# One merged order for all samples, with layer one of a sample moved against the layer zero of the next

## The edit

The rounds, their drains and their clearing of semaphores go. All eight samples are written out in one order (the loop is unrolled), and every count of a semaphore runs on over the samples. The place of a slot is now a number on one axis: image of sample s lies from s to s+1, first from s+1.17 to s+2.17, second from s+2.17 to s+3.01. Before, first began at s+1 and second at s+2. The next sample's projections thus lie beside the last part of first and the last of second, and layer one's taps beside the next sample's scores. Waits that the barrier had covered are written out: the tap weights' load waits for the last values of the sample before, tokens_out for the idft_y of the sample before, the zeroing of XD for its last turn, and v of group 0 for a new semaphore image_ready. The reload of R with the next sample's picture (first_read) stays behind xtr, and moves with it.

```diff
-def schedule(conv, first, second):
-    streams = []
-    if conv:
-        streams.append((list(image_slots()), 1.0))
-    if first:
-        streams.append((list(first_slots()), 1.0))
-    if second:
-        streams.append((list(second_slots()), 0.84 if first else 1.0))
...
+FIRST_AT, FIRST_SHARE = 1.17, 1.0
+SECOND_AT, SECOND_SHARE = 2.17, 0.84
+
+def schedule(samples):
+    parts = [(-1.0, 1.0, 0, -1, list(pipeline(*next_image_slots(0))))]
+    for s in range(samples):
+        parts.append((s, 1.0, 0, s, list(image_slots())))
+        parts.append((s + FIRST_AT, FIRST_SHARE, 1, s, list(first_slots())))
+        parts.append((s + SECOND_AT, SECOND_SHARE, 2, s, list(second_slots())))
     order = []
-    for n, (slots, share) in enumerate(streams):
+    for start, share, stream, s, slots in parts:
         total, done = sum(cost for cost, _ in slots), 0.0
         for at, (cost, slot) in enumerate(slots):
-            order.append((share * done / total, n, at, slot))
+            order.append((start + share * done / total, stream, s, at, slot))
             done += cost
-    for _, _, _, slot in sorted(order, key=lambda entry: entry[:3]):
-        yield from slot
+    for _, _, s, _, slot in sorted(order, key=lambda entry: entry[:4]):
+        for step, i in slot:
+            if step not in NEXT:
+                yield step, s, i
+            elif s + 1 < samples:
+                yield step, s + 1, i
...
-            def begin_round():
-                eng.wait_ge(finished, 4)
-                eng.sem_clear(range(finished.num, finished.num + 1))
-                eng.sem_clear(of_round)
-                for name in begin:
-                    eng.sem_inc(begin[name], 1)
...
-                with eng.Fori(0, samples - 3, 1) as b:
-                    round_of(sample=b + 2, after=b + 3, first=True, before=b)
...
+            def taps_load(s, n):
+                earlier = back(s, n, CHUNKS)
+                if earlier:
+                    eng.wait_ge(c_full["a"], image.past("scores", *earlier))
+                if s and n < 2:
+                    eng.wait_ge(c_full["a"], image.past("values", s - 1, UNITS - 1))
...
+            def xd_zero(s, _):
+                if s:
+                    eng.wait_ge(f_full["d"], head.past("turn", s - 1, 13))
...
+            def tokens_out(s, g):
+                eng.wait_ge(f_full["a"], head.past("tokens", s, g))
+                if s:
+                    eng.wait_ge(f_emptied["d"], head.past("idft_y", s - 1, g))
...
-                for step, i in schedule(conv, first, second):
-                    if step in mine:
-                        mine[step](i)
-                eng.drain().then_inc(finished, 1)
+            for step, s, i in steps_of_all:
+                if step in mine:
+                    mine[step](s, i)
+            eng.drain()
```

More of the change, by code:

```diff
@@ L205, in second_slots @@
         (117, 1, "y_store", [0]))
-def image_jobs():
-    engine = dict(v="d", turn_x="a", row_dft="a", project="d", gn0_mean="d", gn0_var="d", row_idft="d", values="a",
+IMAGE_RING = dict(v="d", turn_x="a", row_dft="a", project="d", gn0_mean="d", gn0_var="d", row_idft="d", values="a",
                   proj="d")
[L212 to L219, removed]
@@ L222, in first_jobs @@
[L222 to L234, removed]
@@ L237, in second_jobs @@
[L237 to L245, removed]
-def schedule(conv, first, second):
-    streams = []
-    if conv:
-        streams.append((list(image_slots()), 1.0))
-    if first:
-        streams.append((list(first_slots()), 1.0))
-    if second:
-        streams.append((list(second_slots()), 0.84 if first else 1.0))
-    if not streams:
-        streams.append((list(pipeline(*next_image_slots(0))), 1.0))
+FIRST_RING = dict(gn1_mean="d", gn1_var="d", mlp="d", tokens="a", xt2="a", mix="a", idft_x="a", idft_y="d")
@@ new lines, in image_jobs, with first_jobs @@
+def image_jobs(steps):
+    for step, s, i in steps:
+        if step == "project" and i >= 6:
+            yield IMAGE_RING[step], step, s, i, 2
+        elif step in IMAGE_RING:
+            yield IMAGE_RING[step], step, s, i
+        elif step == "scores" and i % WCHUNK == 0:
+            yield "a", step, s, i // WCHUNK, i // WCHUNK % 2
+def first_jobs(steps):
+    for step, s, i in steps:
+        if step in FIRST_RING:
+            yield FIRST_RING[step], step, s, i
+        elif step in ("hidden", "dft_y", "turn"):
+            yield "a", step, s, 2 * i
+            yield "d", step, s, 2 * i + 1
+        elif step == "dft_x":
+            yield "d", step, s, 2 * i
+            yield "d", step, s, 2 * i + 1
@@ L269, with second_jobs, back @@
+def second_jobs(steps):
+    for step, s, i in steps:
+        if step in SECOND_RING:
+            yield SECOND_RING[step], step, s, i
+        elif (step == "gram" and i == 0) or step == "chain":
+            yield "d", "chain", s, i
+def back(s, n, per, by=2):
+    at = per * s + n - by
+    return divmod(at, per) if at >= 0 else None
 NORM_ORDER = {"first": [(0, g) for g in range(7)], "second": []}
@@ L281, in __init__ @@
         self.banks, self.places, self.order, counts, last = banks, {}, [], {"a": 0, "d": 0}, [None] * len(banks)
-        for engine, stage, i, *fixed in jobs:
+        for engine, stage, s, i, *fixed in jobs:
             counts[engine] += 1
@@ L321, in hybrid_kernel @@
         banks = [ctx.enter_context(nc.psum_tensor(f"bank{i}", [128, 512], F32)) for i in range(8)]
[L323 to L330, removed]
+        steps_of_all = list(schedule(samples))
+        image = Ring(banks[0:3], image_jobs(steps_of_all))
+        head = Ring(banks[3:6], first_jobs(steps_of_all))
+        rear = Ring(banks[6:8], second_jobs(steps_of_all))
         kept_at, kept_n = places(KEPT)
@@ new lines, in first_residual, with scores_store @@
+            def first_residual(s, _):
+                if s == 0:
+                    eng.dma_start(R, x[0, :, :]).then_inc(residual_in, 16)
+            def scores_store(s, n):
+                if n == 0 and s:
+                    eng.wait_ge(scores_in, 192 * s)
+                eng.wait_ge(c_emptied["a"], image.past("scores", s, n))
+                eng.dma_start(scores_hat[WCHUNK * n:WCHUNK * n + WCHUNK].rearrange("f e m q -> m (f e) q"),
+                              SF[n % 2].rearrange("m f e q -> m (f e) q")).then_inc(scores_out[n % 2], 16)
+                if n + 2 < CHUNKS:
+                    taps_load(s, n + 2)
@@ new lines, in row_store @@
+            def row_store(s, g):
+                eng.wait_ge(f_emptied["a"], head.past("dft_y", s, 2 * g))
+                eng.wait_ge(f_emptied["d"], head.past("dft_y", s, 2 * g + 1))
+                if g == 0 and s:
+                    eng.wait_ge(columns_in[1], 16 * s)
+                for xh in range(2):
+                    for ri in range(2):
+                        p, x0 = 64 * xh + KP * ri, XH * xh + 4 * g
+                        eng.dma_start(scratch[x0:x0 + 4, ri].rearrange("x k h c -> k x (h c)"),
+                                      AY[g % 2][p:p + KP].rearrange("k s (x n) -> k (s x) n", n=192)
+                                      ).then_inc(rows_out[g % 2], 16)
@@ L706, in _ @@
+            eng.wait_ge(stored, 16 * samples)
         @block.gpsimd
@@ new lines, in xn_zeros, with qk_zeros @@
+            def xn_zeros(s, _):
+                if s:
+                    eng.wait_ge(c_full["a"], image.past("scores", s - 1, CHUNKS - 1))
+                eng.memset(XN_FLAT, 0.0).then_inc(xn_zero, 1)
+            def qk_zeros(s, _):
+                eng.wait_ge(c_full["d"], image.past("v", s, 7))
+                eng.wait_ge(c_full["a"], image.past("turn_x", s, 6))
+                for q in (QH[0], QL[0], QH[1], QL[1]):
+                    eng.memset(q[:, :, :, 0:3], 0.0)
+                    edge = eng.memset(q[:, :, :, 59:62], 0.0)
+                edge.then_inc(qk_zero, 1)
@@ new lines, in moments @@
+            def moments(s, i):
+                part, at = norm_at(s, i)
+                b = at % 2
+                mean, var = (ln_mean_var[part][:, b, :, v] for v in range(2))
+                scale, shift = (v[part][:, b] for v in (ln_scale, ln_shift))
+                eng.wait_ge(ln_counted[part], at + 1)
+                if at >= 2:
+                    eng.wait_ge(ln_applied[part], at - 1)
+                after(eng.tensor_scalar(scale, var, 1e-5, None, ALU.add))
+                after(eng.tensor_tensor(scale, scale, par("minus_half"), ALU.pow))
+                if i[0] == 2:
+                    after(eng.tensor_scalar(scale, scale, par("rows"), None, ALU.mult))
+                after(eng.tensor_tensor(shift, mean, scale, ALU.mult))
+                eng.tensor_scalar(shift, shift, -1.0, None, ALU.mult).then_inc(ln_moments[part], 1)
@@ L1115, in _, with room, pixel_values @@
-            rounds(eng, round_of)
+            eng.wait_ge(begin["pe"], 1)
+            def room(ring, emptied, stage, s, i):
+                earlier = ring.before(stage, s, i)
```

(162 more changed lines are left out.)

1483 lines of the change are left out of this document (616 added, 867 removed).

## What the kernel has to compute

```python
# x: (8, 96, 56, 56) fp32
x = x + L0(_gn(x))   # 7x7 local attention: qkv projection, a 7x7 convolution of q and k gives 49 scores
                     # a pixel and head, softmax over the 49, weighted sum of v, projection
x = x + L1(_gn(x))   # per sample: 3x3 depthwise convolution, its nine weights a channel from a small MLP
t = tokens(x)        # (8, 3136, 96)
t = t + L2_attn(_ln_t(t))  # linear, relu, 2-D FFT, diagonal complex product, relu, inverse FFT, linear
t = t + L2_ffn(_ln_t(t))   # 96 -> 384 -> 96, rounded to 8-bit floats (5, 2) at the products
t = t + L3_attn(_ln_t(t))  # attention without a softmax, 6 heads
t = t + L3_ffn(_ln_t(t))   # as L2_ffn, other weights
```

## Baseline

| | |
|---|---|
| time, median of 3 | 3332.42 us (3323.1 to 3335.54) |
| the profiled execution | 3321.52 us, its span 3319.4 us |
| PE busy | 2372.8 us (71%), 18252 matmuls |
| DVE busy | 1674.5 us (50%) |
| ACT busy | 1468.4 us (44%) |
| POOL busy | 958.8 us (29%) |
| mean granted TensorE clock | 0.829 |
| DMA | 402.48 MB, mean 121 GB/s |

### Profiler output for the unedited kernel

One profiled execution on the slowest core, in us unless ns is written; L12 is line 12 of the kernel. 1 busy time (PEld: TensorE's weight loads), 2 busy tenths in 40 slices (PEclk: granted clock), 3 DMA queues, 4 the chain that ended last, 5 costly groups with the idle time before them and its releaser, 6 DMA issues. The chain is left out here.

```text
span 3319.4 us, 51540 instructions
## 1 busy us (share of the span) xinstructions
PE 2372.8 (71%) x18252; PEld 1732.9 (52%) x18252; DVE 1674.5 (50%) x4566; ACT 1468.4 (44%) x3111; POOL 958.8 (29%) x1511
## 2 busy tenths in 40 slices
PE   5464576687778777887777777877788777737756
PEld 1063265456655565655654665556565565415624
DVE  7611251456356554647364735655464736473543
ACT  6520113324455354625453445534463545345645
POOL 0000001005321353216221632135321622173143
PEclk9997778887879788978888888978888888857755
DMA  2346636752565266443655256525644366402100
GB/s 99 129 118 138 182 116 140 185 172 63 134 162 164 72 156 143 141 135 102 124 164 165 67 134 162 164 71 152 146 137 141 104 126 174 146 1 64 41 1 15
DMA packets 318728, 402.48 MB, mean 121 GB/s; under 512 B 242270, under 2 KB 283500, under 8 KB 289084
## 3 DMA queue, kind: packets, MB, share of 16 engines
q1 hardware_dynamic: 318460, 399.01, 44.7%
HBM read 323.42 MB, written 75.50 MB: 120 GB/s over the span
## 5 line engine op out<-in xcount | busy, mean ns | idle before, releaser
L890 PE MATMUL bank<-arena 128*98 128x168 f16 x5040 | 466.0, 255 | 176.9 <-DMA arena<-taps_hat 72.4
L890 PEld LDWEIGHTS bank<-arena 128*98 128x98 f16 x5040 | 441.1, 137 | 200.5 <-issue 118.0
L911 PE MATMUL bank<-arena 128*32 128x224 f32 (+1 forms) x3264 | 361.1, 488 | 161.3 <-DMA arena<-bands 161.3
L911 PEld LDWEIGHTS bank<-arena 128*32 128x32 f32 x3264 | 175.4, 131 | 355.1 <-issue 349.8
L789 POOL CAST arena<-arena 128x512 fp8e5<-128x512 f16 x336 | 252.1, 762 | 334.9 <-DVE arena L1672 334.4
L1303 ACT ACTIVATE arena<-bank 128x512 f16<-128x512 f32 x336 | 194.6, 594 | 241.0 <-PE bank L1051 162.5
L1223 ACT ACTIVATE arena<-arena,second_ln_shift,second_ln_scale 128x96 fp8e5<-128x96 f32 (+1 forms) x672 | 257.5, 458 | 60.9 <-POOL second_ln_shift L777 60.8
L1582 DVE SCALAR_TENSOR_TENSOR arena<-arena,taps 96x3136 f32<-96x3136 f32 x72 | 249.6, 3467 | 0.2
L773 POOL TENSOR_TENSOR second_ln_scale<-second_ln_scale,kept 128x4 f32<-128x4 f32 x168 | 224.2, 1334 | 14.0
L1182 ACT ACTIVATE arena<-bank 96x224 f32<-96x224 f32 x112 | 39.3, 351 | 424.9 <-PE bank L911 424.9
L1051 PE MATMUL bank<-arena,ff_w1q 96*128 96x512 fp8e5 x336 | 143.3, 454 | 116.1 <-ACT arena L1295 90.1
(11 more groups left out here) (197 smaller groups left out, 5016.4 us busy)
## 6 DMA issues: line engine op xcount, KB each, us to landing
arena<-bands SPq DMA_DIRECT2D x112, 1344.0 KB, 6.1
arena<-taps_hat SPq DMA_DIRECT2D x80, 1029.0 KB, 7.0
scratch<-arena SPq DMA_DIRECT2D x224, 96.0 KB, 2.5
arena<-x_in SPq DMA_DIRECT2D x17, 1176.0 KB, 10.4
scores_hat<-arena SPq DMA_DIRECT2D x80, 192.9 KB
arena<-dft_x_in SPq DMA_DIRECT2D x56, 196.0 KB, 2.9
arena<-idft_x_in SPq DMA_DIRECT2D x56, 196.0 KB, 4.5
arena<-scratch SPq DMA_DIRECT2D x8, 1344.0 KB, 8.1
```

What stands on the lines that cost most here:

```text
L890: mm = eng.matmul(bank[0:2 * TAPS, 168 * i:168 * i + 168], WF[n % 2][:, low, i, ky, :], q[g % 2][:, at, :, ky:ky + H], start=(ky == 0 and ...
L911: mm = eng.matmul(bank[32 * h:32 * h + 32, 112 * i:112 * (i + n)], VT[:, PB * u + w - 1, 32 * h:32 * h + 32], BAND[u % 2][:, at:at + (n - ...
```

## Expected

No engine is full; the in-order streams' waits for each other bound a round. From 3332 us, 120 (six rounds at 20) and 15 for other barriers go off, 25 for the tail comes on: 3222, predicted as 3225, range 3120 to 3320.

## Measured

Faster: a run takes 1.1% less time than it did.

The changed kernel takes 3293.28 us (median of five runs, 3280.86 to 3301.97), the kernel before 3332.42 us in the same comparison (3319.48 to 3337.54). The ratio is 0.9892 with a 95% interval of 0.9856 to 0.9928: faster by 1.1%, where 3.2% was forecast. The profiled executions have spans of 3319.4 and 3278.9 us, 40.5 us apart.

A forecast was written before the change was run, and what follows sets the result against it.

The forecast's parts named there:

- the term that was held for the small one: At the start of each round: removing the barrier with its refill gives another 5 us or so a round.
- The barriers outside the six full rounds: Outside the six full rounds: removing the other barriers was to save 15 us in all.
- The move was put at some 15 us a round: In the projections: moving taps, statistics and image out was to save some 15 to 20 us a round.
- what the taps do to the scores: Under the scores: they get back some of the projections' saving, since their low parts are made on DVE too; unsized.
- where the forecast had them: Layer one's nine taps, 31 us of DVE a sample, were taken to lie in the stretch of projections.
- The premise that they would leave a crowded part for a free one: Taps leave a stretch with DVE at 17.20 of 20 us for the scores, where DVE has 4.56.
- The tail came out as forecast: After the last values, 430 us before: the end of the preceding sample's first is pushed in, adding some 25 us.
- The strongest way to end slower: Taps delay projections and scores, R's reload comes late: seven samples cost 7 us more each, giving 3400 us; slower had 0.10.

## Afterwards

### Why the prediction was right in its direction and wrong in its size

**The main cause of the measured gain is the barrier, not the move.** With the barriers gone and layer one left where it was, the kernel took 0.9816 of the time before (0.9789 to 0.9842). With layer one and everything behind it moved by 0.17 of a round as well, which is the whole change, it took 0.9892 (0.9856 to 0.9928). So the removal of the barriers, with the hardware loop that they closed, brought 1.8%, and the move took 0.8% back. The forecast was 3225 us with a range of 3120 to 3320; measured were 3293.28 us. The time lies in the range, but the gain is 39 us where 107 were forecast. That the kernel got faster at all is due to the term that was held for the small one.

**The barrier was sized too small.** It was put at some 5 us a round. With it alone removed the round fell from 360.5 to 350.8 us, by 9.7. Of these 4.4 lie between the last banded values and the next sample's first v matmul, where TensorE had sat 4.30 us at its queue, and 3.5 in the projections behind it, whose first eight matmuls took 2.00 us after the barrier, at a granted clock of 0.50, and 1.13 without it. The barriers outside the six full rounds were put at 15 us; with the barriers alone removed the front of the kernel, up to the v of sample 2, fell by 19.3 us and the tail by 2.3.

**The move was put at some 15 us a round and brought 0.5.** This is the step that failed: 15 to 20 us were to leave the projections, the scores to take a little back, and a round to be 20 us shorter in all, with 5 of it from the barrier. The projections did shrink as forecast, from 46.5 to 29.4 us, and the scores, which were expected to get longer, shrank too, from 107.4 to 89.4. But of what arrives elsewhere the forecast asked only what the taps do to the scores, and not where the rest of the moved stream lands. The banded values grew from 155.3 to 174.7 us and the wait between scores and softmax from 15.0 to 22.8, and the sum of a round with the move (350.3) is the one without it (350.8). In the round of image sample 4 the move lowered TensorE's busy time from 276.8 to 268.8 us: the projections' own matmuls took 29.3 us instead of 38.3, and the granted clock of their part rose from 0.77 to 1.00. It raised the idle time from 77.1 to 82.7. Half the move (0.09 of a round) did bring something: the round was 343.9 us and TensorE's idle time 69.2.

**The 0.8% that the move took back is the tail.** Against the kernel with the barriers alone removed, the changed one has a tail longer by 37.6 us (459.0 against 421.4), a last sample longer by 3.6 up to its last banded values, and is 7.1 us shorter before it: together 34 us, as between the spans (3278.9 and 3244.7).

**Why the values grew.** The work came to them. In the stream of layer one and L2_attn the tokens, hidden and dft_y steps follow the taps. In a round of the kernel before, the groups of TensorE from 1301 to 1464 us, which are the values, hold nearly nothing of the dft_y and hidden steps, 28 and 56 matmuls a sample (line, shapes, count, busy, mean ns, idle before):

```profile
L980 PE MATMUL bank<-arena,kept 128*128 128x384 f32 x4 | 1.5, 493 | 0.0
...
L972 PE MATMUL bank<-w1a,arena 97*128 97x192 f32 x2 | 0.5, 326 | 0.0
```

In the changed kernel, from 1239 to 1421 us, they hold most of them:

```profile
L934 PE MATMUL bank<-w1a,arena 97*128 97x192 f32 x48 | 11.3, 389 | 1.2 <-ACT arena L1194 1.2
L942 PE MATMUL bank<-arena,kept 128*128 128x384 f32 x24 | 10.0, 544 | 0.0
```

That is 19.3 us more of TensorE in a stretch that grew by 19.4 in the mean. These matmuls had filled the scores and the wait behind them. With half the move, 24 hidden and 16 dft_y matmuls of a round's lay in the values, and the stretch was 162.2 us in the mean, between the two. The stretch was not slowed by its own band loads, the transfers that bring the softmax's result back for the values: in the same windows TensorE's wait for them is 3.1 us after and 13.7 before.

**Why the wait behind the scores grew.** The scores of a sample go to DRAM and come back before the first row_idft, and TensorE has all streams in one order, so that a row_idft that waits holds every stream. Before, the last scores group was evicted at once (timeline; start, duration):

```profile
1255.46 1.71 PE L890 MATMUL bank<-arena 128*98 128x168 f16 x21
...
1258.46 0.67 ACT L1172 ACTIVATE arena<-bank,descale 98x504 f32<-98x504 f32 x1
...
1271.85 1.32 PE L900 MATMUL bank<-arena,kept 121*112 121x294 f32 x2 [4.93 <-DMA arena<-scores_hat]
```

In the changed kernel the taps are still running at that point, and the eviction stands in ScalarE's order behind a normalization of the second stream that waits for GpSimd:

```profile
1537.86 1.71 PE L852 MATMUL bank<-arena 128*98 128x168 f16 x21
...
1541.95 3.47 DVE L1544 SCALAR_TENSOR_TENSOR arena<-arena,taps 96x3136 f32<-96x3136 f32 x1
1542.26 4.07 POOL L739 TENSOR_TENSOR second_ln_scale<-second_ln_scale,kept 128x4 f32<-128x4 f32 x1
...
1547.36 1.54 ACT L1185 ACTIVATE arena<-arena,second_ln_shift,second_ln_scale 128x96 f32<-128x96 f32 x4 [3.10 <-POOL second_ln_shift L743]
...
1548.81 0.66 ACT L1128 ACTIVATE arena<-bank,descale 98x504 f32<-98x504 f32 x1
...
1562.62 1.32 PE L862 MATMUL bank<-arena,kept 121*112 121x294 f32 x2 [8.75 <-DMA arena<-scores_hat]
```

From the eviction to the first row_idft it is 13.4 us before and 13.8 after, so the trip through DRAM is the same. The eviction comes 9.2 us after the last scores matmul (1539.57 to 1548.81) instead of 1.3. With eight of the nine taps shortened to one row the eviction came 2.5 us after the last scores and the wait fell from 22.8 to 16.5 us, which shows that the taps hold it. Meanwhile layer one, whose matmuls had filled this wait, has nothing for TensorE yet: 18.5 us of 50.4 busy, against 30.5 of 45.0 before. The short taps didn't mend that (18.9 of 43.2 busy): layer one's first matmuls stand behind the first row_idft in the one order (1564.70 us after 1562.62 in the changed kernel), so they wait for the transfer too. When the move was halved, the wait was 15.7 us, TensorE had 31.7 of 50.1 there, and the whole kernel took 0.9704 of the time before.

**The taps were not where the forecast had them.** It took the window from 1160 to 1180 us of the kernel before, with 17.20 us of VectorE, for the projections. The first scores matmul of that round starts at 1151.0 and the taps run from 1134.2 to 1198.5, so they lay for the most part beside the scores already. With the barriers gone and the taps shortened where they had always been, the scores fell by 12.1 us and the projections by 0.6. The taps cost the round 13.8 us there and 12.5 us at the new place. The premise that they would leave a crowded part for a free one was wrong.

**The tail came out as forecast, but larger.** The last part of the preceding sample's L2_attn falls behind the last values, for 25 us by the forecast; the tail grew from 423.7 to 459.0 us, by 35.3. With the last three samples drawn together it was 426.6, but the rounds and the last sample before it grew by 25.2 us and the kernel took 0.991 of the time before. Leaving the move out gave 421.4 with rounds no longer than with it, so the longer tail is the price of starting everything behind layer zero later, and drawing in the end alone does not win it back. In the sum the front of the kernel, samples 0 and 1 up to the v of sample 2, brought 23.8 us (741.35 to 717.52), the five rounds between the v of samples 2 and 7 brought 5 x 10.2 = 51, the last sample 1.0, and the tail took 35.3: 40.5 us, as in the spans.

**The strongest way to end slower did not happen.** It had the taps on VectorE hold up the projections and the scores, and the reload of the residual R come late for the projection's add, at 7 us a sample. The scores got shorter by 18 us, and the add waited for its matmul alone, 29.4 us in the whole kernel against 27.8 before, never for a transfer. What this way had right is the direction of one price: taps beside the end of the scores held the last eviction.

### What to carry to other kernels

Split a change that does two things before you size it, since here one half brought 1.8% and the other took 0.8% back. When work is moved in a software pipeline, follow it to the place where it arrives: count which matmuls fill each wait today, above all the wait of an in-order queue for a trip through DRAM, and keep that filler there. Count what a later start adds to the tail. And try a part of the move: half of it gave 0.9704 of the time before, the whole 0.9892. Find the stage that a window belongs to by the first start of a stage's own instruction, not by how busy the engines look.

### What the runs showed of the hardware that was not expected

A GpSimd instruction on four numbers a partition can take about four times as long while a long VectorE instruction runs beside it. The layer norm's power on GpSimd in the changed kernel (durations min, median, max):

```profile
L739 POOL TENSOR_TENSOR second_ln_scale<-second_ln_scale,kept x168: 1037/1038/4072, 765.7 to 3255.1; 128x4 f32<-128x4 f32 x168
L742 POOL TENSOR_TENSOR second_ln_shift<-second_ln_mean_var,second_ln_scale x168: 200/201/3192, 766.8 to 3256.2; 128x4 f32<-128x4 f32 x168
```

and with eight of nine taps on one row, the median tap 265 ns instead of 3474:

```profile
L739 POOL TENSOR_TENSOR second_ln_scale<-second_ln_scale,kept x168: 1037/1038/1199, 764.5 to 3152.2; 128x4 f32<-128x4 f32 x168
L742 POOL TENSOR_TENSOR second_ln_shift<-second_ln_mean_var,second_ln_scale x168: 200/201/363, 765.6 to 3153.3; 128x4 f32<-128x4 f32 x168
```

In the changed kernel 56 of the 224 powers of both streams overlap a tap and take 2.24 us in the mean, the others 1.05 us; 22 of them take over 2 us. With the barriers alone gone it was 16 over 2 us, with short taps none. The tap reads two tensors in SBUF. By the Trainium skill's GPSIMD Engine Reference, section 1 (Specifications), GpSimd's interfaces to SBUF are shared with VectorE and contend with VectorE instructions that have two SBUF inputs; the durations here agree with it (4072 ns at most against 1199). This blocking is a part of the 9.2 us by which the last eviction came late: the power that began at 1542.26 us took 4.07 us beside the tap of 1541.95; it ended 0.9 us after the tap did, where it takes 1.04 us alone. How much of the round it costs was not measured by itself.
